# Attention plus adaptive-kernel convolution on one core: other instruction orders, a split first load, bf16 matmuls at the start, and a last feed-forward in four banks

### Which function is being tuned?

```python
x = x + attention(gn(x))      # gn: each channel of each image normalised over its 32x32 pixels
x = x + adaptive(gn(x))
# attention: q, k, v = 1x1 projections; 4 heads, windows of 16 pixels of a row;
#   softmax(q k^T / sqrt(8) + Bbias) v
# adaptive: counts k per pixel from |x - upsample(downsample(x))|, scaled by each image's min and max;
#   cosine similarity of each pixel with its 9 neighbours; ranks; exp(sim) of the k best as weights;
#   enhanced = weighted sum of neighbours + gn(x) * gamma + beta
#   return enhanced + w2 relu(w1 enhanced + b1) + b2
# x is (16, 32, 32, 32) f32
```

### What was edited?

- The load of the first four images is cut in two halves on two queues; the small parameter loads are 4 descriptors of 32 rows in place of 8 of 16 rows, twice; the first normalisation is done in halves, each with its own count.
- PE issues 50 bf16 matmuls of 128 x 288 on a constant tile after the first VectorE step, before it waits for parameters.
- At the start v of group 0 is copied by VectorE, not ScalarE; the sums of beta move behind the q projections; the first scores no longer wait for the copies of v nor for the second half of q; the scales of groups 1 to 3 are worked out after the first two score shifts.
- k and q projections are calls per half, and these, the score steps, pixel transposes, copies and residuals of groups 0 to 3 are put in another order on PE, ACT and DVE.
- For the last group: the transposed weights go into two banks and are copied by two engines; the hidden layer has four banks, its second ReLU half is done by VectorE, and the output is summed in three turns with a final addition per half; `make_base(3)` and `second_scales(3)` come later.

```diff
+WARM = 50
...
+        ps_wT2 = bank[4]
         ps_band = [[bank[6], bank[7]] * 2] * (G - 1) + [[bank[6], bank[7], bank[2], bank[3]]]
         ps_agg = [bank[6], bank[7]]
-        ps_hid = [bank[0], bank[1]]
+        ps_hid = [[[bank[0], bank[1]]] * 2] * (G - 1) + [[[bank[0], bank[1]], [bank[2], bank[3]]]]
         ps_ends = bank[5]
         ps_rank = bank[5][:, 0:K2 * W]
...
-        SOON_PARTS = 2 * NI + 1
-        PARTS = 2 * NI + 1
+        SOON_PARTS = NI + 1
+        PARTS = NI + 1
...
-            sp.dma_start(x_all[:, 0:T], images_of(x_d, 0)).then_inc(s_xin[0], 16)
+            sp.dma_start(x_all[:, 0:BANK], images_of(x_d, 0)[:, 0:BANK]).then_inc(s_xin[0], 16)
+            def by_image(d, i, lo, hi):
+
+                return d.rearrange("(h i c) n -> i h c n", h=HALVES, i=NI)[i, :, :, lo:hi]
+
             for i in range(NI):
-                for half in range(HALVES):
-                    own, of = i * C + half * CL, half * 64 + i * CL
-                    sp.dma_start(par[own:own + CL, 0:SOON], par_d[of:of + CL, 0:SOON]).then_inc(s_soon, 16)
+                sp.dma_start(par[i * C:(i + 1) * C, 0:SOON], by_image(par_d, i, 0, SOON)).then_inc(s_soon, 16)
             for g in range(1, G):
                 sp.dma_start(x_all[:, g * T:(g + 1) * T], images_of(x_d, g)).then_inc(s_xin[g], 16)
             sp.dma_start(par[:, SOON_ROWS:NPAR], par_d[:, SOON_ROWS:NPAR]).then_inc(s_par, 16)
             for i in range(NI):
-                for half in range(HALVES):
-                    own, of = i * C + half * CL, half * 64 + i * CL
-                    sp.dma_start(par[own:own + CL, SOON:BY_CHANNEL], par_d[of:of + CL, SOON:BY_CHANNEL]) \
-                      .then_inc(s_par, 16)
+                sp.dma_start(par[i * C:(i + 1) * C, SOON:BY_CHANNEL], by_image(par_d, i, SOON, BY_CHANNEL)) \
+                  .then_inc(s_par, 16)
...
+            def run_clock(n):
+
+                for _ in range(n):
+                    pe.matmul(bank[5][:, 408:512], ident, par[:, 0:104], start=True, stop=True, skip_group_check=True)
+
+            pe.wait_ge(s_init, 1)
+            for _ in range(WARM):
+                pe.matmul(ps_rank, rank0[:, 0:P], rank0[:, :], start=True, stop=True, skip_group_check=True)
             pe.wait_ge(s_soon, 16 * SOON_PARTS)
             pe.wait_ge(s_cast, 3)
 
-            def project_k(g):
-                pe.wait_ge(s_xh, g + 1)
-                for n in range(2):
-                    if n == 0:
-                        after(pe, s_sub, g, NB, -1)
-                    else:
-                        after(pe, s_pTc, g, NB, -1)
-                    for i in range(NI):
-                        own, at = slice(i * C, (i + 1) * C), (i - n) % NI * C
-                        ins = pe.matmul(ps_kq[n][at:at + C, :], wk_n[own, own], xh[own, n * BANK:(n + 1) * BANK],
-                                        start=True, stop=True)
-                    ins.then_inc(s_proj, 1)
-
-            def project_q(g):
-                pe.wait_ge(s_xh, g + 1)
-                for n in range(2):
-                    pe.wait_ge(s_k, 2 * g + n + 1)
-                    for i in range(NI):
-                        own, at = slice(i * C, (i + 1) * C), (i - n) % NI * C
-                        ins = pe.matmul(ps_kq[n][at:at + C, :], wq_n[own, own], xh[own, n * BANK:(n + 1) * BANK],
-                                        start=True, stop=True)
-                    ins.then_inc(s_proj, 1)
+            def project_k(g, n):
+                pe.wait_ge(s_xh, n + 1 if g == 0 else g + 2)
+                if n == 0:
+                    after(pe, s_sub, g, NB, -1)
+                else:
+                    after(pe, s_pTc, g, NB, -1)
+                for i in range(NI):
+                    own, at = slice(i * C, (i + 1) * C), (i - n) % NI * C
+                    ins = pe.matmul(ps_kq[n][at:at + C, :], wk_n[own, own], xh[own, n * BANK:(n + 1) * BANK],
+                                    start=True, stop=True)
+                ins.then_inc(s_proj, 1)
+
+            def project_q(g, n):
+                pe.wait_ge(s_k, 2 * g + n + 1)
+                for i in range(NI):
+                    own, at = slice(i * C, (i + 1) * C), (i - n) % NI * C
+                    ins = pe.matmul(ps_kq[n][at:at + C, :], wq_n[own, own], xh[own, n * BANK:(n + 1) * BANK],
+                                    start=True, stop=True)
+                ins.then_inc(s_proj, 1)
 
             def project_v(g, n):
 
-                if n == 0:
-                    pe.wait_ge(s_xh, g + 1)
+                pe.wait_ge(s_xh, n + 1 if g == 0 else g + 2)
                 if n == 0 and g > 0:
...
-                    pe.wait_ge(s_vc, 2 * g + 2)
-                    pe.wait_ge(s_q, 2 * g + 2)
+                    if g > 0:
+                        pe.wait_ge(s_vc, 2 * g + 2)
+                    pe.wait_ge(s_q, 2 * g + 1)
                     if g == 0:
                         pe.wait_ge(s_kfirst, 16 * LABELS)
                     else:
                         pe.wait_ge(s_kslots, 16 * KDMA[g + 1])
                     if g == 0:
                         pe.wait_ge(s_bias3, 1)
-                if n == 2 and g == 0:
-                    pe.wait_ge(s_kslots, 16 * KDMA[1])
+                if n == 2:
+                    pe.wait_ge(s_q, 2 * g + 2)
+                    if g == 0:
+                        pe.wait_ge(s_kslots, 16 * KDMA[1])
                 s = ps_s[n % 2]
...
             def transpose_weights(g):
                 pe.wait_ge(s_w, g + 1)
                 for b in range(XB // 2):
-                    ins = pe.transpose(ps_wT[0:WIDE, b * P:(b + 1) * P], wpair[:, b * P:b * P + WIDE], ident)
+                    to, at = (ps_wT2, b - 2) if g == G - 1 and b > 1 else (ps_wT, b)
+                    ins = pe.transpose(to[0:WIDE, at * P:(at + 1) * P], wpair[:, b * P:b * P + WIDE], ident)
                 ins.then_inc(s_wT, 1)
 
             def make_band(g, b):
...
                 if b == 0:
                     pe.wait_ge(s_tapsel, 1)
                     pe.wait_ge(s_wTc, g + 1)
+                if b == 2 and g == G - 1:
+                    pe.wait_ge(s_wTv, 1)
...
-                if n == 1:
+                if n == 1 and g < G - 1:
                     pe.wait_ge(s_hc, 4 * g + 2)
                 for u in range(2):
                     for i in range(NI):
                         own = slice(i * C, (i + 1) * C)
                         at = (i + u) % NI * C
-                        ins = pe.matmul(ps_hid[u][at:at + C, :], pc("w1", u * P + i * C, C)[own],
+                        ins = pe.matmul(ps_hid[g][n][u][at:at + C, :], pc("w1", u * P + i * C, C)[own],
                                         enh[own, n * BANK:(n + 1) * BANK], start=True, stop=True)
                     ins.then_inc(s_h, 1)
 
-            def ffn_out(g):
-
-                if g == 0:
+            def ffn_out(g, turn):
+
+                if g == 0 and turn == 0:
                     pe.wait_ge(s_w2n, 1)
-                pe.wait_ge(s_hc, 4 * g + 4)
-                for turn in range(2):
+                if g < G - 1:
+                    parts = ((0, turn), (1, 1 - turn)) if turn < 2 else ()
+                    if turn == 0:
+                        pe.wait_ge(s_hc, 4 * g + 4)
+                    elif turn == 1:
+                        pe.wait_ge(s_half, g + 1)
+                else:
+                    parts = (((0, 0),), ((0, 1), (1, 0)), ((1, 1),))[turn]
                     if turn == 1:
-                        pe.wait_ge(s_half, g + 1)
-                    for n in range(2):
-                        u = n ^ turn
-                        for i in range(NI):
-                            at = (i + u) % NI * C
-                            ins = pe.matmul(ps_agg[n][i * C:(i + 1) * C, :], w2_n[at:at + C, u * P + at:u * P + at + C],
-                                            hid[at:at + C, (2 * n + u) * BANK:(2 * n + u + 1) * BANK], start=False,
-                                            stop=True, skip_group_check=True)
+                        pe.wait_ge(s_half, G)
+                    elif turn == 2:
+                        pe.wait_ge(s_f, G)
+                    if turn > 0:
+                        pe.wait_ge(s_hv, turn)
+                    if turn < 2:
+                        pe.wait_ge(s_hc, 4 * g + 1 + turn)
+                for n, u in parts:
+                    for i in range(NI):
+                        at = (i + u) % NI * C
+                        ins = pe.matmul(ps_agg[n][i * C:(i + 1) * C, :], w2_n[at:at + C, u * P + at:u * P + at + C],
+                                        hid[at:at + C, (2 * n + u) * BANK:(2 * n + u + 1) * BANK], start=False,
+                                        stop=True, skip_group_check=True)
+                if parts:
                     ins.then_inc(s_half if turn == 0 else s_f, 1)
 
-            project_k(0)
+            project_k(0, 0)
             project_v(0, 0)
             project_v(0, 1)
+            project_k(0, 1)
```

(188 more changed lines are left out.)

213 lines of the change are left out of this document (112 added, 101 removed).

### Where does the old version spend its time?

One profiled execution on the slowest core, in us unless ns is written; L12 is line 12 of the kernel. 1 busy time (PEld: TensorE's weight loads), 2 busy tenths in 40 slices (PEclk: granted clock), 3 DMA queues, 4 the chain that ended last, 5 costly groups with the idle time before them and its releaser, 6 DMA issues.

```text
span 237.2 us, 9021 instructions
## 1 busy us (share of the span) xinstructions
PE 186.8 (79%) x3972; PEld 137.4 (58%) x3972; DVE 177.8 (75%) x456; ACT 112.6 (47%) x196; POOL 69.5 (29%) x68
## 2 busy tenths in 40 slices
PE   0396898899989979995999979568999469387753
PEld 0054557666777875565978835467789217276610
DVE  2894767898888789999998869968964593874312
ACT  2454563477982226747853244274321354555140
POOL 9999100079200001790000008900000189200000
PEclk9997999999999999997999999979965967979998
DMA  4944113230310320033002300200000000100002
GB/s 145 331 130 130 45 30 65 93 89 6 56 35 3 128 57 6 3 112 72 0 3 94 90 3 4 91 3 0 3 3 3 1 3 24 70 0 3 3 3 88
DMA packets 9175, 12.01 MB, mean 51 GB/s; under 512 B 1840, under 2 KB 6192, under 8 KB 9136
## 3 DMA queue, kind: packets, MB, share of 16 engines
q1 hardware_dynamic: 8192, 10.91, 15.3%
q10 hardware_dynamic: 944, 0.53, 0.9%
HBM read 5.14 MB, written 4.19 MB: 39 GB/s over the span
## 4 chain that ended last, share of the span: by engine, by line
issue 43%; PE 19%; POOL 18%; DVE 7%; POOLq 6%; ACT 5%; DVEq 1%; ACTq 0%
PE bank L660 4%; PE bank L674 4%; POOL v_slots L1691 3%; POOL k_slots L1675 3%; POOL enh L1736 3%; PE bank L712 3%; PE bank L565 2%; POOLq L1722 2%; POOL enh L1733 2%; ACT x2T L1066 2%; POOL up_d L1723 2%; POOLq L1735 1%; PE bank L635 1%; PE bank L696 1%; PE bank L586 1%
## 5 line engine op out<-in xcount | busy, mean ns | idle before, releaser
L1721 POOL TENSOR_TENSOR x2T<-x2p 128x512 f32<-128x512 f32 x4 | 6.5, 1626 | 125.0 <-ACT x2p L994 125.0
L1373 DVE TENSOR_TENSOR planes<-x2p 128x1088 f32<-128x1088 f32 x16 | 24.9, 1598 | 1.4 <-ACT x2p L994 1.4
L1050 ACT ACTIVATE x2T<-bank 102x512 f32<-102x512 f32 x32 | 18.1, 593 | 11.7 <-PE bank L635 11.7
L674 PE MATMUL bank<-planes,x2T 102*32 102x32 f32 x1024 | 16.7, 236 | 6.4 <-issue 5.2
L553 PE MATMUL bank<-v_slots,probsT 128*32 128x128 f32 x512 | 18.4, 287 | 3.4 <-DVE attn L1311 3.3
L660 PE MATMUL bank<-wT,tapsel 36*102 36x128 f32 x256 | 19.9, 293 | 1.3 <-issue 0.7
L635 PE MATMUL bank<-par,x2p 128*102 128x128 f32 x128 | 19.4, 288 | 1.6 <-ACT x2T L1050 1.5
L1060 ACT ACTIVATE planes<-bank 102x512 f32<-102x512 f32 x16 | 9.6, 598 | 22.1 <-PE bank L660 22.1
L565 PE MATMUL bank<-tokens,attn 128*128 128x64 f32 x128 | 20.0, 308 | 0.0
L674 PEld LDWEIGHTS bank<-planes,x2T 102*32 102x32 f32 x1024 | 15.5, 131 | 7.6 <-issue 5.8
L565 PEld LDWEIGHTS bank<-tokens,attn 128*128 128x128 f32 x128 | 18.2, 220 | 2.7 <-issue 2.0
(11 more groups left out here) (155 smaller groups left out, 384.3 us busy)
## 6 DMA issues: line engine op xcount, KB each, us to landing
x_all<-in_x SPq DMA_DIRECT2D x4, 512.0 KB, 4.3
v_mem<-v_sb SPq DMA_DIRECT2D x4, 512.0 KB, 2.6
v_slots<-v_mem SPq DMA_DIRECT2D x28, 64.0 KB, 2.5
out<-x_all SPq DMA_DIRECT2D x3, 512.0 KB, 2.6
k_slots<-k_sb SPq DMA_DIRECT2D x18, 64.0 KB
k_slots<-k_sb SPq DMA_DIRECT2D x24, 32.0 KB, 2.2
out<-x_all SPq DMA_DIRECT2D x2, 256.0 KB, 2.1
par<-in_par SPq DMA_DIRECT2D x1, 337.0 KB, 6.0
```

The source lines that it names most:

```text
L674: ins = pe.matmul(ps_agg[n][i * C:(i + 1) * C, r * W:(r + 1) * W], x2T[0:REACH, at:at + C], band_v[0:REACH, row // R8, row % R8, i, :], st ...
L1050: act.activation(x2T[0:REACH, b * BANK:(b + 1) * BANK], ps_xT[b % 2][0:REACH, :], ACT.Copy) \
L1373: dve.tensor_tensor(plane(q), x2p[:, PW:PW + ROWS], x2p[:, PW + shift:PW + shift + ROWS], ALU.mult) \
```

### What were the times without the change?

| | |
|---|---|
| time, median of 2 runs | 241.32 us (239.68 to 242.95) |
| profiled execution: its time, its span | 238.97 us, 237.2 us |
| PE, DVE, ACT busy in the span | 186.8 us (79%), 177.8 us (75%), 112.6 us (47%) |
| mean granted clock of PE | 0.932 |

### What was expected?

Bound at the start by loads, small steps and cold matmuls, in the middle by PE with waits, at the end by the last group's chain; 2.5, 1 and 4 us, together 7.5 us off 241.3 us, gave 234 us, range 228 to 240.

### What happened to the run time?

The edit saved 4.8% of the run time.

The kernel before took 239.27 us (median of 10 runs), the changed one 230.01 us (median of 11, lowest 225.67). Compared in their undisturbed executions, the ratio is 0.9518 (95% interval 0.9438 to 0.9597), so about 11.5 us or 4.8% are gone, and the time that goes with this ratio, 227.7 us, lies just under the range that was given. The profiled execution of the changed kernel took 233.29 us, its span is 231.5 us, at a mean granted clock of 0.926. Of the eleven times only one is longer, 917.01 us; its cause isn't known.

What follows compares the result with a forecast made beforehand.

Steps and rivals of the forecast that it cites:

- start: Loads, small steps and cold matmuls before the first scores: these about 3.5 us sooner, 2.5 us counted as reaching later work.
- middle: PE's stretch between 20 and 200 us: reordering adds no work, two 3.1 us waits may shrink; 1 us gain, 4 either way.
- end: Last group's chain: ReLU and output waits nearly go, output and final additions overlap, transposed-weight copy halved, base step moved; 4 us.

### Why was the prediction right in direction and too small in size?

The forecast was 234 us, 228 to 240, from three terms: start 2.5 us, middle 1 us, end 4 us. Measured were 4.8% or 11.5 us, just outside. A part of the miss is in the base: the sum started from 241.3 us, the median of two runs, and ten runs gave 239.27 us; 11.5 us off 241.3 us would have been 229.8 us, inside the range. Of the terms, one came out as said, one had its size wrong, and one its mechanism.

**The main cause: the new orders of the middle, about 6.4 us; this is the term that was mis-sized.** The prediction said that other orders add no work, and that the two large waits of PE, 3.1 us each, may shrink while others appear; it counted 1 us, 4 us either way. With the middle's order lists alone put back as before, the kernel went from 0.952 to 0.984 of the time before; without the new end, the same lists moved it from 0.995 to 0.974. The gain comes with the second part of the lists, from ScalarE's third probability copy of group 2 on: with only the part ahead of it put back the kernel took 0.957. In the traces it stands between the second input of group 1 and that of group 3. That stretch took 95.6 us in the kernel before and 97.9 us in both kernels with the old orders and the new start, and 87.2 to 90.4 us in the five traces that have the new orders there as they are. PE's row of it, kernel before, changed, start alone changed, start and middle changed (windows; the first number behind the range is its length, the next PE's busy time, and the granted clock is the third number from the end):
```profile
92.20:187.80 95.60, 82.45 (x1841) 64.05 (x1833) 80.82 (x199) 44.47 (x80) 21.96 (x18) 0.91 0.10 30
```
```profile
95.50:185.90 90.40, 82.52 (x1841) 62.68 (x1833) 75.45 (x199) 43.65 (x80) 20.30 (x18) 0.92 0.11 32
```
```profile
94.90:192.80 97.90, 85.69 (x1841) 67.04 (x1833) 80.52 (x199) 44.45 (x80) 21.96 (x18) 0.88 0.10 30
```
```profile
93.90:181.10 87.20, 79.58 (x1840) 60.07 (x1833) 75.30 (x199) 43.50 (x79) 20.25 (x18) 0.98 0.11 33
```
PE's work is the same in all four. Its idle time fell from 13.2 to 7.9 us with the change, and from 12.2 to 7.6 us in the other pair. Of the two large waits one is gone and the other went from 3.1 to 1.8 us, and no wait that appeared is over 0.8 us. So what the forecast had wrong is that new waits would make up for the old ones: about 5 us of idle time are gone, and not 1.

**The granted clock is a second part, of uncertain size; the forecast's middle had no term for it.** Before the change PE stood still for 3.1 us at 106.3 us, and the granted clock was 0.50 for the next 3.4 us; the same wait in two other traces, one execution each, was followed by 10.2 us at 0.50. At that level the 32 value matmuls took 1.93 us in place of 1.08. The Trainium skill (TensorE: Matmul & The Clock Gate, What's actually happening) says that the slow level is the default and activity releases it. The trace agrees in that PE stood still before the fall, but not on how long the fall lasts: in one of the stretches of 10.2 us PE was busy for 9.21 us and the clock stayed at 0.50. In the first pair of rows above the clock is nearly the same (0.91 and 0.92) and gives nothing of the 5.2 us; in the second it is 0.88 and 0.98, and PE's busy time is 6.1 us shorter. Over all runs the mean granted clock was 0.917 to 0.935 for the four kernels with the old orders in the second part of the middle (the kernel before: 0.925), and 0.944 to 0.961 for the six with the new ones. The middle's lists alone moved it by 0.014 and 0.032; with the spread of the 39 runs of the kernel before, 1.5 us for 0.01 of clock, an estimate puts 2 to 5 us of the middle's gain on the clock. That the fall follows from the wait in each case isn't shown; the clock was at half also in long stretches that no wait of PE over 0.8 us precedes, such as 170 to 184 us in the changed kernel.

**Where the wait at 106.3 us came from** is half settled. It ended with VectorE's normalisation, which stood behind five one-column steps; two of them took 1.15 and 2.13 us in place of 0.16, each ending together with an operation of GpSimd on 128 partitions that had begun just before it. The Trainium skill (SBUF — State Buffer, Who interferes with whom) says that a VectorE instruction with two inputs in SBUF contends with a GpSimd instruction that reads SBUF, and that the ports they share are an exclusive lock; the trace agrees, with 106.75 and 106.74 us for the two ends. Moving just these steps away in the kernel before removed the wait, but other waits did appear there, of 1.6 and 1.0 us, for the extremes and the neighbour sums: the ratio was 0.9897, which is not told from nothing, and not the middle's 2.7%. Moving them back in the changed kernel cost 2.9 us in the stage behind the second input of group 1 and 0.5% of the time, within the uncertainty. Which of the other moves bring the gain wasn't tried one by one and stays open.

**The end was right: 4 us forecast, 3.9 us measured.** From the second input of group 3 to the last addition four traces show 46.2 to 46.6 us with the old end and six show 42.2 to 43.2 us with the new one. PE's waits of 1.45 and 1.34 us for the ReLU are gone, as said.

**The start was the step that failed in its mechanism.** The prediction had the first xh 0.6 to 0.9 us sooner and the first scores 3.5 us sooner. In all seven traces with the 32-row parameter loads xh came 2.7 to 3.3 us later (11.1 to 11.7 against 8.4 us), and in the changed kernel the first scores came 1.2 us later. Between xh and the scores 1.8 us were won, but the prediction had no term for the merged parameter loads, fewer transfers of the same bytes. With the first load alone put back to 16-row transfers the parameters landed at 6.85 us in place of 9.90 us, and the first scores came at 19.5 us, 0.3 us sooner than before the change. The Trainium skill (DMA: Bandwidth & Descriptors, Why a DMA increments its semaphore by 16 and not by 1) says that the number of engines a transfer uses is the largest up to 16 that divides the slowest dimension of both patterns; the 32-row pattern has an outermost dimension of 2, the 16-row one of 16, and the traces agree in that the 128 packets of this load ran from 4.1 to 9.1 us with at most 3 under way at once, in place of 3.3 to 6.0 us with up to 12. Yet that repair didn't make the kernel faster (ratio 0.9604 in place of 0.9518): the next limits, ScalarE's issuing of transfers and a half clock of 10.3 us behind PE's wait for it, took it back, and group 1 began at 45.1 us either way. The 50 bf16 matmuls did what was said of them, 1.93 to 1.06 us for the first projections, and were worth more than the 0.8 us counted: without them group 1 began 2.5 us later and the kernel took 0.979 of the time before (by the medians 1.4% more than with them, not 2.7%). In sum the changed start gave 1.2 us (ratio 0.9948, not told from nothing) in place of 2.5.

So 2.5 + 1 + 4 = 7.5 us was forecast and 1.2 + 6.4 + 3.9 = 11.5 us measured. That the time missed the range by only 0.3 us is in part luck: the start gave 1.3 us less than its term, against 5.4 us more from the middle.

### What carries over to other kernels?

A new order of the same work is to be priced by PE's idle time over a stretch that holds the same matmuls in both kernels, and not by a stage that work has left. One wait closed by itself may bring nothing, as others open behind it (here 3.1 us went and 2.6 us came); it was the whole set of moves that paid. The granted clock is read beside it, in windows, as here it differed between stretches of the same work. An operation that lasts many times its usual length is worth laying beside GpSimd's row. And before two transfers are merged into one, look at the outermost dimension of the pattern: here half the transfers for the same bytes were there 3 us later.

### What did the runs show of the hardware that was not expected?

- Merged parameter loads, two-level pattern of 2 x 16 rows: issue took 0.62 us each in place of 0.42, at most 3 packets were under way at once in place of up to 12, and ScalarE's first use came at 9.90 us in place of 6.95 us.
- A VectorE step on one column took 2.13 us in place of 0.16 us while GpSimd subtracted 128 x 1024 elements.
- After a wait of PE of 3.1 us at the same place the granted clock was 0.50 for 3.4 us in one trace and for 10.2 us in two others, with the same orders behind it; in one of these PE was busy for 9.21 of the 10.2 us.
